# Next batch's tokens turned by DMA transposes; query products and row sums as 64-row pieces in the side streams

## The chip, the core and the metric

One Trainium2 chip, one of its cores. A core has TensorE (PE, matrix products into PSUM), VectorE (DVE), ScalarE (ACT), GpSimd (POOL) and SyncE (SP, which here only issues DMAs), each with its own instruction queue; they meet through semaphores. The metric is the device time of one execution of the whole program, in microseconds (us), median of the runs.

## The reference, cut to what matters

```python
x  = L0_attn_x                       # (16, 1024, 256)
xn = _layernorm(x)                   # over the 256 features
# attention, 16 heads of 16 features, query = key = value
q      = einsum('bnhd,hed->bnhe', xn.reshape(B, N, 16, 16), Wq)
attn   = softmax(einsum('bnhe,bmhe->bhnm', q, q) / NORM)
s      = einsum('bhnm,bmhe->bnhe', attn, q).reshape(B, N, D) @ Wp.T + bp
# feed-forward with a spike count
h      = square(relu(xn @ W_fc.T))   # 1024 hidden features
y      = h @ W_proj.T
g      = silu(spike_count(y, steps=5) / 5)
out    = x + s * g
```

## The kernel before

The 16 batches run one after the other. Within a batch of 1024 tokens the spine is attention: the scores of four heads for 128 keys and 512 queries are two **tiles** (two matmuls of 49 rows each, side by side in the array's upper and lower 64 rows, L695), ScalarE takes the exponential of a tile (128x1024, L868), and four column-tiled fp32 matmuls add the products with the values and the sums of the weights into the bank `acc` (L668). There are 128 tiles in a batch, and two PSUM buffers for scores, so tile n+2 waits for the exponential of tile n.

TensorE's program is written out by hand in 40 **turns** (`TURNS`, from `BLOCKS`: 32 turns of three tiles, 8 of four; counted here from 0 to 39). A turn is: sums of tiles seven back (`LAG`), two score tiles, **side work**, the third score tile, and in a turn of four more side work and the fourth tile.

The side work is the rest of the layer. A group is what fills one of the three spare banks `aux`: `fc` (16 a batch, one 128-feature slice of the hidden layer for 512 tokens), `y` (4), `proj` (4), and for the next batch `xt` (4: tokens turned so that features lie on partitions), `q` (4: query products) and `c` (2: sums of the squared queries of each head). An fp32 value is kept as two fp16 halves, so a product is three fp16 matmuls. `fc`, `y` and `proj` groups are cut into pieces of 64 rows. Two streams of pieces, rows 0 to 63 and rows 64 to 127, run at the same time in the two halves of the array; a group is done by one stream in its half of the contraction, and by the other stream one group later, into the same bank. The later stream's first piece of a group waits for the earlier stream's last (`half_ready`, L598). A bank is taken only when VectorE has emptied it of its former group (`bank_free`, L746). In this text a **column step** is the time of one pair of pieces 256 columns wide; an `fc` piece counts two.

`streams` lists the groups of both streams in the four stretches of a batch (turns 0 to 8, 9 to 17, 18 to 30, 31 to 39), and `slot_starts` deals them to turns, group by group, in shares of 3 for a turn of three tiles and 4 for a turn of four. `xt`, `q` and `c` groups stand outside the streams: they are whole 128-row groups put at the end of a turn's side work (`PLAIN`; `whole_group` from L602).

What surrounds them: VectorE normalises the next batch in place in `x_tok` (L906), TensorE turns it (L637), VectorE splits the result into `xn_t` (L945, L952) and empties `fc` groups in two steps, `r` (L978) and `h_t` (L984), and `q` groups in two, `q_hi` (L919) and `q_lo` (L921). GpSimd squares `r` and writes the low half of `h_t` (L1244, L1247), for which the `y` groups wait. SP stores queries and loads them again as the next batch's `key_stack` and `query_stack`. The first batch's own `xt`, `q` and `c` are made ahead of the loop. A second way through the program (`exact`) is taken only when a bound on the values is broken; it isn't taken here.

Of the kernel before, what the change touches and what calls it, by code (L numbers as in the profile page):

```python
# [19 lines left out]
ALU = mybir.AluOpType  # L20
# [23 lines left out]
SHARE = [3, 4, 3, 3, 3]  # L44
# [55 lines left out]
TAIL = [(PROJ, k) for k in range(2, 4)]  # L100

BANK = {FC: [k % KF % 3 for k in range(16)], Y: [1, 2, 1, 2], PROJ: [2, 0, 2, 0], XT: [0, 0, 2, 0], Q: [0, 2, 2, 1], C: [1, 0]}
TERMS = ((0, 0), (0, 1), (1, 0))
PIECES = {FC: 6, Y: 48, PROJ: 12}
COLUMNS = {FC: 2, Y: 1, PROJ: 1}
PLAIN = [(XT, 2, 0, 0), (XT, 3, 1, 0), (Q, 0, 1, -1), (Q, 1, 3, 0), (Q, 2, 3, -1), (Q, 3, 5, 0), (C, 0, 5, -1), (C, 1, 7, 0)]
# [14 lines left out]
def bank_of(kind, k, first):  # L123

    return (k + 2) % 3 if first and kind == FC and k < KF else BANK[kind][k]

# [6 lines left out]
def streams(first, last):  # L133
# [8 lines left out]
    return [(early, [12] * len(early[0])), (second, [60, 48]),  # L142
            ([[(0, FC, k) for k in range(9, 16)] + [(0, PROJ, 0), (0, PROJ, 1)], [(0, FC, k) for k in range(8, 16)] + [(0, PROJ, 0)]], [12] * 9),
            ([[(0, Y, 2), None if last else (1, FC, 0), (0, Y, 3)], [(0, PROJ, 1), (0, Y, 3), (0, Y, 2)]], [60, 48])]


def slot_starts(begin, end, lengths):


    share = [SHARE[i % len(BLOCKS)] for i in range(begin, end)]  # L150
    at, slot, starts = 0, begin, []
    for n, length in enumerate(lengths):
        upto = max(slot + 1, begin + round((at + length) / sum(lengths) * (end - begin)))
        own = share[slot - begin:upto - begin]
        starts += [(at + length * sum(own[:i]) / sum(own), slot + i) for i in range(upto - slot)]
        at, slot = at + length, upto
    return starts


def plan(first, last, exact):  # L160
# [4 lines left out]
    for n, (pair, lengths) in enumerate(streams(first, last)):  # L165
        if not pair[0]:
            continue
        starts = slot_starts(begins[n], begins[n + 1], lengths)
# [12 lines left out]
        for at, rows, group, i in sorted(pieces):  # L181
# [3 lines left out]
            later = group in opened or any(other[0] < at - COLUMNS[kind] * i for other in own if other[1] != rows)  # L185
            if exact:
# [6 lines left out]
        if last:  # L193
            continue
        whole = []
        if n == 1:
            whole = [(XT, k, (6 if first else 10) + k) for k in range(2)]
        if n == 2:
            at = [[index for start, index in starts if 12 * half - 1e-6 <= start < 12 * half + 12 - 1e-6] for half in range(9)]
            whole = [(kind, k, at[half][which]) for kind, k, half, which in PLAIN]  # L200
        for kind, k, slot in whole:
            if not (exact and kind == C):
                slots[slot].append((1, kind, k, None, 0, True, True))
                ends[(1, kind, k)] = slot + 0.98
# [16 lines left out]
class Signals:  # L221


    def __init__(self, sem, way):
# [9 lines left out]
        self.xnt_set = sem(f"{way}_xnt_set")  # L234
        self.y_set = sem(f"{way}_y_set")
# [32 lines left out]
        self.stack_in = [sem(f"{way}_stack_in{g}") for g in range(NG)]  # L268
        self.half_done = {kind: sem(f"{way}_half_{kind}") for kind in PIECES}
# [3 lines left out]
def build(nc, x, wq_t, wq_e, wp_s, bp, wfc_t, wfc_rows, wproj_t, consts, q_scratch, c_scratch, q_own_scratch,  # L273
# [6 lines left out]
    with ctx:  # L280
# [16 lines left out]
        head_sum = sb("head_sum", [P, KD, H], BF16)  # L297
# [49 lines left out]

        q_own = q_store[:, :, :].rearrange("p t d -> p (t d)").rearrange("p (k n) -> p k n", k=KD)
# [72 lines left out]
        def _(sp):  # L421
# [14 lines left out]
            def run(s, exact):  # L436
                stack_loads = 16 * (4 if exact else 14)

                def load_x(b):
                    wait_apart(sp, s.pe_done[XT], b * 4)  # L440
# [58 lines left out]
                def load_checks():  # L499

                    sp.wait_ge(s.pe_done[XT], B * 4)
                    sp.wait_ge(s.vones_set, B * 4)
                    sp.dma_start(fc_rows[:, :, :], wfc_rows.rearrange("(k p) d -> p k d", p=P)).then_inc(checks_in, 16)
# [17 lines left out]
                load_x(1)  # L521
# [3 lines left out]
                def body(b, parity, first, last):  # L525
# [32 lines left out]
        def _(pe):  # L558
            def run(s, exact):
# [6 lines left out]
                def half_piece(b, parity, kind, k, rows, i, begins, ends, bank):  # L566
# [8 lines left out]
                    half = k // 2  # L575
                    if kind == Y:
# [21 lines left out]
                def half_ready(b, kind, k):  # L598

                    return s.half_done[kind], b * COUNT[kind] + (k + 1 - (AHEAD if kind == FC else 0))  # L600

                def whole_group(b, parity, kind, k, bank):  # L602
# [43 lines left out]
                    else:  # L646
                        pe.wait_ge(s.sq_set, b * 4 + (2 * k + 2))
                        for chunk in range(KD):
                            ins = nc.tensor.matmul(bank[0:H, :], head_sum[:, chunk, :], q_sq[:, chunk, k * HALF:(k + 1) * HALF],  # L649
# [63 lines left out]
                pe.wait_ge(w_set, 4)  # L713
# [20 lines left out]
                def body(b, parity, first, last):  # L734
# [11 lines left out]
                    def bank_free(group):  # L746

                        offset, kind, k = group
                        bank = bank_of(kind, k, first and offset == 0)
# [5 lines left out]
                    def side(piece):  # L755
# [7 lines left out]
                        bank = aux[bank_of(kind, k, first and offset == 0)]  # L763
# [53 lines left out]
        def _(act):  # L817
            def run(s, exact):
                def x_hi(k, bank):
                    chunk, half = k % 2, k // 2  # L820
                    act.wait_ge(s.pe_done[XT], k + 1)
                    nc.scalar.activation(xn_t16[0][:, 0, chunk, half * HALF:(half + 1) * HALF], bank[:, :], ACT.Copy,
# [498 lines left out]
```

## Time and profile before

| | us |
|---|---|
| median of 3 runs | 2478.75 |
| the runs | 2477.44, 2478.75, 2481.17 |
| span of the profiled execution | 2478.1 |
| one batch in the middle of it | 150.3 to 150.5 |
| TensorE busy | 2409.4 (97%) |
| ScalarE busy | 1998.7 (81%) |
| VectorE busy | 1525.2 (62%) |
| GpSimd busy | 728.3 (29%) |

The profiled execution's span, from its first to its last instruction, is within 0.7 us of the median of the runs. Busy shares are averages over the span; a TensorE instruction's recorded time overlaps the next one's, so the path is read from the starts. "Idle before" names what ended an engine's wait.

### The profile page before, as it was taken

The page shows a single profiled execution, that of the slowest core. Times are in us where ns is not written, and L with a number is a line of the kernel's source. Part 1 is how long each engine was busy: PE and PEld are TensorE (multiplying, and loading weights), DVE is VectorE, ACT ScalarE, POOL GpSimd, SP SyncE. Part 2 cuts the span into 40 slices and gives each one's busy share as a digit, 9 for nine tenths or more (in the row PEclk, how much of TensorE's full clock was granted, in tenths as well). Part 3 has the DMA queues.
Part 4 walks back from the last instruction along what each step waited for, and adds up shares of the span by engine and source line. Part 5 has one row for each costly group of instructions (what it writes and reads, how often), then busy time and mean ns, then how long its engine had stood idle before and what let it go on. Part 6 is the DMA issues. An engine that isn't in the chain of part 4 may idle for free.

```text
span 2478.1 us, 67896 instructions
## 1 busy us (share of the span) xinstructions
PE 2409.4 (97%) x25556; PEld 1007.1 (41%) x25556; DVE 1525.2 (62%) x2579; ACT 1998.7 (81%) x2123; POOL 728.3 (29%) x681
## 2 busy tenths in 40 slices
PE   6999999999999999999999999999999999999996
PEld 2434344443444434344343444434444343443343
DVE  7356665566555676565666655665566765656664
ACT  3878888888888888888888888888888888888785
POOL 5123322233322233222333222333222332223420
PEclk8999999999999999999999999999999999999999
DMA  5021120201203011030211202112020110302100
GB/s 144 11 61 45 37 86 19 75 32 53 69 19 88 33 46 61 27 96 19 58 48 39 84 19 74 32 56 68 18 88 35 46 61 26 97 19 59 65 19 27
DMA packets 61645, 127.60 MB, mean 51 GB/s; under 512 B 15889, under 2 KB 17170, under 8 KB 58898
## 3 DMA queue, kind: packets, MB, share of 16 engines
q1 hardware_dynamic: 61042, 122.86, 15.9%
q8 instruction: 215, 3.52, 0.6%
q14 instruction: 100, 0.82, 0.1%
q10 hardware_dynamic: 288, 0.39, 0.1%
HBM read 89.11 MB, written 34.08 MB: 50 GB/s over the span
## 4 chain that ended last, share of the span: by engine, by line
PE 94%; DVE 2%; ACT 2%; issue 1%; DMA 0%; ACTq 0%; SPq 0%; POOL 0%; DVEq 0%; POOLq 0%
PE acc L668 39%; PE scores L695 22%; PE aux L581 14%; PE aux L572 13%; PE aux L587 2%; PE aux L563 2%; ACT e L868 2%; PE aux L637 2%; PE aux L649 1%; DMA q_scratch<-q_lo 0%; DVE cnt L996 0%; DMA const<-consts 0%; DVE h_t L984 0%; DVE acc_t L1030 0%; DVE r L978 0%
## 5 line engine op out<-in xcount | busy, mean ns | idle before, releaser
L868 ACT ACTIVATE e<-scores 128x1024 f32<-128x1024 f32 x2048 | 1956.7, 1025 | 427.5 <-PE scores L695 424.7
L668 PE MATMUL acc<-e,v_ones 128*32 128x512 f32 (+1 forms) x10240 | 1015.5, 514 | 7.3 <-issue 4.1
L695 PE MATMUL scores<-query_stack,key_stack 49*128 49x512 f16 x4096 | 693.0, 382 | 20.4 <-ACT e L868 16.1
L1244 POOL TENSOR_TENSOR r_squared<-r 128x512 f32<-128x512 f32 x256 | 268.6, 1049 | 902.3 <-DVE r L978 883.8
L668 PEld LDWEIGHTS acc<-e,v_ones 128*32 128x32 f32 x10240 | 267.5, 109 | 476.8 <-issue 356.7
L572 PE MATMUL aux<-xn_t,w_fc 64*128 64x512 f16 x3024 | 452.2, 377 | 2.7 <-DVE y_sb L959 1.8
L581 PE MATMUL aux<-w_proj,h_t 64*128 64x256 f16 x6144 | 436.0, 269 | 0.0
L695 PEld LDWEIGHTS scores<-query_stack,key_stack 49*128 49x128 f16 x4096 | 157.9, 94 | 593.6 <-ACT e L868 513.4
L581 PEld LDWEIGHTS aux<-w_proj,h_t 64*128 64x128 f16 x6144 | 333.3, 94 | 98.9
L1247 POOL TENSOR_TENSOR h_t<-r_squared,h_t 128x512 f16<-128x512 f32 x256 | 308.9, 1207 | 37.3 <-POOL r_squared L1244 1.7
L1009 DVE STREAM_TRANSPOSE acc_t<-acc 128x512 f32<-128x512 f32 x128 | 91.4, 714 | 309.4 <-PE acc L668 307.2
L572 PEld LDWEIGHTS aux<-xn_t,w_fc 64*128 64x128 f16 x3024 | 170.4, 95 | 166.7 <-issue 2.7
L996 DVE SCALAR_TENSOR_TENSOR cnt<-y_sb,cnt 128x512 f32<-128x512 f32 x256 | 224.3, 876 | 7.7
L978 DVE TENSOR_SCALAR r<-aux 128x512 f32<-128x512 f32 x254 | 173.1, 681 | 62.2 <-PE aux L572 61.3
L1232 POOL COPY v_ones<-x_tok 128x512 f32<-128x512 f32 x64 | 39.6, 621 | 574.7 <-PE acc L668 574.7
L984 DVE SCALAR_TENSOR_TENSOR h_t<-aux,r 128x512 f16<-128x512 f32 x256 | 177.0, 692 | 32.9 <-ACT r L846 6.5
L959 DVE TENSOR_SCALAR y_sb<-aux 128x512 f32<-128x512 f32 x64 | 41.2, 686 | 190.2 <-PE aux L581 190.2
L587 PE MATMUL aux<-w_p,res 64*128 64x256 f16 x1488 | 142.1, 269 | 0.0
L587 PEld LDWEIGHTS aux<-w_p,res 64*128 64x128 f16 x1488 | 106.4, 94 | 23.2
L1226 POOL TENSOR_TENSOR q_sq<-q_hi 128x512 bf16<-128x512 f16 x64 | 66.6, 1041 | 160.7 <-DVE q_hi L919 160.7
L919 DVE TENSOR_SCALAR q_hi<-aux 128x512 f16<-128x512 f32 x64 | 43.6, 682 | 101.9 <-PE aux L563 101.9
L945 DVE TENSOR_SCALAR xn_t<-aux 128x512 f16<-128x512 f32 x60 | 41.5, 691 | 91.8 <-PE aux L637 91.8
(74 smaller groups left out, 1064.6 us busy)
## 6 DMA issues: line engine op xcount, KB each, us to landing
key_stack<-q_scratch SPq DMA_DIRECT2D x381, 64.0 KB
query_stack<-q_scratch SPq DMA_DIRECT2D x381, 64.0 KB
x_tok<-x SPq DMA_DIRECT2D x16, 1024.0 KB, 4.9
x_out<-x SPq DMA_DIRECT2D x32, 512.0 KB, 3.8
out<-x_out SPq DMA_DIRECT2D x31, 512.0 KB, 2.7
q_scratch<-q_hi SPq DMA_DIRECT2D x32, 256.0 KB
q_scratch<-q_lo SPq DMA_DIRECT2D x32, 256.0 KB
query_stack<-c_scratch SPq DMA_DIRECT2D x128, 4.0 KB
```

Source lines behind the costliest of these rows:

```text
L572: return nc.tensor.matmul(bank[:, :], w_fc16[here, x, part, f * P:(f + 1) * P], xn_t16[parity][here, y, part, half * HALF:(half + 1) * HAL ...
L581: return nc.tensor.matmul(bank[:, t * D:(t + 1) * D], h_t16[here, x, f, col:col + P], w_proj16[here, y, f, :], start=begins and i == 0, st ...
L587: return nc.tensor.matmul(bank[:, t * D:(t + 1) * D], res16[here, x, half, pair, col:col + P], w_p16[here, y, pair, :], start=begins and i ...
L668: ins = nc.tensor.matmul(acc[STRIP * n:STRIP * (n + 1), cols], v_ones[:, j, G * g + n, :], e[:, tile, n % 2, cols], start=j == 0 and low = ...
L695: return nc.tensor.matmul(bank, key_stack[base:base + 49, at, j * P:(j + 1) * P], query_stack[base:base + 49, at, half * HALF:(half + 1) * ...
L868: nc.scalar.activation(e[:, tile % NE, :, :], scores[tile % 2][:, :, :], ACT.Exp, scale=4.0 if exact else SCORE_SCALE).then_inc(s.exp_done, 1)
L978: nc.vector.tensor_scalar(r[:, k % 2, :], bank[:, :], 0.0, 1.0 if exact else HS ** 0.5 / (XS * WS), ALU.max, ALU.mult).then_inc(s.relu_set, 1)
L984: nc.vector.scalar_tensor_tensor(h_t16[:, 0, k % KF, :], bank[:, :], HS ** 0.5 / (XS * WS), r[:, k % 2, :], ALU.mult, ALU.mult).then_inc(s ...
L996: nc.vector.scalar_tensor_tensor(cnt[:, k, :], y_sb[:, k % 2, :], thresholds[n], cnt[:, k, :], ALU.is_ge, ALU.add).then_inc(s.cnt_link, 1)
L1009: nc.vector.transpose(acc_t[:, :, :].rearrange("p c r -> p (c r)"), acc[:, :]).then_inc(s.acct_set, 1)
L1244: nc.gpsimd.tensor_tensor(r_squared[:, :], tile, tile, ALU.mult).then_inc(s.rsq_set, 1)
L1247: nc.gpsimd.tensor_tensor(h_t16[:, 1, f, :], r_squared[:, :], h_t16[:, 0, f, :], ALU.subtract).then_inc(s.h_set, 1)
```

## The change

Batch b+1's tokens, for b from 0 to 14:

- After VectorE has normalised them, GpSimd splits them into two fp16 halves (`split_x`, four times two instructions of 128x512) in `x16`, the memory of `q_store`, which the ordinary way doesn't use before its end. The factor 1024 that fp16 needs is now in the normalisation (`inv_std`) and taken out again where the sums are split (`RS / XS`).
- SP issues eight DMA transposes (`turn_x`), each 128x512 fp16, straight into `xn_t`. They stand in SP's queue after the load of the batch after (`load_x`) and ahead of the store and load of the output halves. TensorE's 16 transposes a batch and VectorE's 8 splits a batch are gone, for the loop's batches; the first batch is still turned by TensorE.
- `q` and `c` groups are now pieces (3 and 2 for each stream) and stand in the third stretch's streams, one after each `fc` group (`QUERIES`). The matrix of the row sums is widened with zeros to 128 columns.
- `slot_starts` deals a whole stretch at once, in shares of 13 and 20, without regard for where a group ends. Banks are renumbered to suit.

```diff
-SHARE = [3, 4, 3, 3, 3]
+SHARE = [13, 20, 13, 13, 13]
+QUERIES = [(1, Q, 0), (1, Q, 1), (1, Q, 2), (1, Q, 3), (1, C, 0), (1, C, 1)]
-PIECES = {FC: 6, Y: 48, PROJ: 12}
+PIECES = {FC: 6, Y: 48, PROJ: 12, Q: 3, C: 2}
...
-            ([[(0, FC, k) for k in range(9, 16)] + [(0, PROJ, 0), (0, PROJ, 1)], [(0, FC, k) for k in range(8, 16)] + [(0, PROJ, 0)]], [12] * 9),
+    third = [(0, FC, k) for k in range(9, 16)]
+    if not last:
+        third = [group for pair in zip(third, QUERIES) for group in pair] + third[len(QUERIES):]
+    third.append((0, PROJ, 0))
+    return [(early, 12 * len(early[0])), (second, 108),
+            ([third + [(0, PROJ, 1)], [(0, FC, 8)] + third], 108 if last else 140),
...
     share = [SHARE[i % len(BLOCKS)] for i in range(begin, end)]
+    return [(length * sum(share[:i]) / sum(share), begin + i) for i in range(end - begin)]
...
+                def turn_x(b, parity):
+                    wait_apart(sp, s.pe_done[FC], (b - 1) * 16)
+                    for k in range(KD * NH):
+                        chunk, half = k % 2, k // 2
+                        tiles = slice(4 * half, 4 * half + 4)
+                        wait_apart(sp, s.x16_set, (b - 1) * 4 + (2 * half + 2))
+                        for part in range(2):
+                            sp.dma_start_transpose(
+                                xn_t16[parity][:, part, chunk, half * HALF:(half + 1) * HALF].rearrange("p (t n) -> p t n", t=4),
+                                x16[:, part, chunk, tiles, :].rearrange("p t f -> p (t f)")).then_inc(s.xt_in[k], 16)
...
                     if not last and not first:
                         load_x(b + 1)
+                    if not last and not exact:
+                        turn_x(b + 1, 1 - parity)
...
+                    if kind == Q:
+                        chunk = k % 2
+                        if begins and i == 0:
+                            pe.wait_ge(s.xt_in[k], b * 32)
...
+                def split_x(b, i):
+                    tiles = slice(2 * i, 2 * i + 2)
+                    own = x_tok[:, tiles, :].rearrange("p t (c f) -> p c t f", c=KD)
+                    wait_apart(pool, s.xn_set, b * 8 + (2 * i + 2))
+                    nc.gpsimd.tensor_copy(x16[:, 0, :, tiles, :], own).then_inc(s.x16hi_set, 1)
+                    pool.wait_ge(s.x16hi_set, (b - 1) * 4 + (i + 1))
+                    nc.gpsimd.tensor_tensor(x16[:, 1, :, tiles, :], own, x16[:, 0, :, tiles, :], ALU.subtract).then_inc(s.x16_set, 1)
...
+                            tasks += [((3.5 if first else 9.5) + (0.6 if first else 0.8) * i, split_x, (b + 1, i)) for i in range(4)]
```

**TensorE, side work of turn 19 in the loop.** Before: `fc` 10 (bank 2) beside `fc` 9 (bank 1), then a whole `xt` group.

```order
L572 MATMUL aux2<-xn_t1,w_fc 128x512
L572 MATMUL aux1<-xn_t1,w_fc 128x512
...
L572 MATMUL aux2<-xn_t1,w_fc 128x512
L572 MATMUL aux1<-xn_t1,w_fc 128x512
L751 REGISTER_ALU
L637 MATMUL aux0<-const,x_tok 128x128 x4
L383 REGISTER_ALU
L695 MATMUL scores1<-query_stack,key_stack 128x512 x2
```

After: the last pair with `fc` 8 (bank 0), three pairs of `q` 0 (bank 2) beside `fc` 9 (bank 1), then `fc` 10, which takes bank 0.

```order
L592 MATMUL aux1<-xn_t1,w_fc 128x512
L592 MATMUL aux0<-xn_t1,w_fc 128x512
L599 ISA
L600 MATMUL aux2<-xn_t0,w_q16 128x512
L592 MATMUL aux1<-xn_t1,w_fc 128x512
...
L783 REGISTER_ALU
L592 MATMUL aux0<-xn_t1,w_fc 128x512
L592 MATMUL aux1<-xn_t1,w_fc 128x512
L384 REGISTER_ALU
L727 MATMUL scores1<-query_stack,key_stack 128x512 x2
```

The `xt` group has left the turn, `q` 0 has come in, and `fc` 8 ends and `fc` 10 begins in one and the same bank within one piece of side work, three pairs apart.

**GpSimd, first batch.** Before, after the inverse deviation come the squares of `fc` 5, 6 and 7 (the rows with `r_squared` and `h_t`), without anything between.

```order
L1219 TENSOR_TENSOR rstd<-var_eps,minus_half 128x8 [waits bounded_veps_set]
L1244 TENSOR_TENSOR r_squared<-r 128x512 [waits bounded_h_set,bounded_relu_set]
L1247 TENSOR_TENSOR h_t<-r_squared,h_t 128x512 [waits bounded_rsq_set,bounded_hhi_set]
```

After, the stretch between the squares of `fc` 6 and of `fc` 7:

```order
L1290 TENSOR_TENSOR h_t<-r_squared,h_t 128x512 [waits bounded_rsq_set,bounded_hhi_set]
L1260 CAST q_store<-x_tok 128x2x256 [waits bounded_xn_set]
L1262 TENSOR_TENSOR q_store<-x_tok,q_store 128x2x256 [waits bounded_x16hi_set]
L1260 CAST q_store<-x_tok 128x2x256 [waits bounded_xn_set]
L1262 TENSOR_TENSOR q_store<-x_tok,q_store 128x2x256 [waits bounded_x16hi_set]
L1260 CAST q_store<-x_tok 128x2x256 [waits bounded_xn_set]
L1262 TENSOR_TENSOR q_store<-x_tok,q_store 128x2x256 [waits bounded_x16hi_set]
L1287 TENSOR_TENSOR r_squared<-r 128x512 [waits bounded_h_set,bounded_relu_set]
```

Three of the four splits now stand ahead of the square of `fc` 7 (the first stands ahead of that of `fc` 6).

## Rows read from the trace of the kernel before

**Rows 1.** The page: busy us (share) xinstructions; then the chain's shares

```profile
PE 2409.4 (97%) x25556; PEld 1007.1 (41%) x25556; DVE 1525.2 (62%) x2579; ACT 1998.7 (81%) x2123; POOL 728.3 (29%) x681
...
PE 94%; DVE 2%; ACT 2%; issue 1%; DMA 0%; ACTq 0%; SPq 0%; POOL 0%; DVEq 0%; POOLq 0%
```

**Rows 2.** Timeline of PE, turn 24's side work: start, us, engine, line, what

```profile
1190.43 1.46 PE L572 MATMUL aux<-xn_t,w_fc 64*128 64x512 f16 x12
1191.73 0.38 PE L695 MATMUL scores<-query_stack,key_stack 49*128 49x512 f16 x2
```

**Rows 3.** Timeline of PE, a whole turn of three tiles with eleven column steps

```profile
1240.54 1.50 PE L668 MATMUL acc<-e,v_ones 128*32 128x256 f32 x16
1241.97 0.61 PE L695 MATMUL scores<-query_stack,key_stack 49*128 49x512 f16 x4
1242.41 1.37 PE L581 MATMUL aux<-w_proj,h_t 64*128 64x256 f16 x22
...
1243.93 1.50 PE L668 MATMUL acc<-e,v_ones 128*32 128x512 f32 x16
```

**Rows 4.** Timeline of PE, turn 16, four tiles, and the next turn's start

```profile
1157.17 1.92 PE L668 MATMUL acc<-e,v_ones 128*32 128x512 f32 x16
...
1159.47 1.04 PE L581 MATMUL aux<-w_proj,h_t 64*128 64x256 f16 x16
1160.53 0.39 PE L695 MATMUL scores<-query_stack,key_stack 49*128 49x512 f16 x2
...
1161.77 0.64 PE L668 MATMUL acc<-e,v_ones 128*32 128x512 f32 x4
```

**Rows 5.** Timeline of PE, around an `xt` group

```profile
1135.96 1.37 PE L581 MATMUL aux<-w_proj,h_t 64*128 64x256 f16 x22
1137.25 0.66 PE L637 MATMUL aux<-const,x_tok 128*128 128x128 f32 x4
1137.84 0.39 PE L695 MATMUL scores<-query_stack,key_stack 49*128 49x512 f16 x2
```

**Rows 6.** Timeline of PE, around a `q` group

```profile
1174.76 0.81 PE L572 MATMUL aux<-xn_t,w_fc 64*128 64x512 f16 x6
1175.50 0.82 PE L563 MATMUL aux<-xn_t,w_q 128*128 128x512 f16 x3
1176.26 0.39 PE L695 MATMUL scores<-query_stack,key_stack 49*128 49x512 f16 x2
```

**Rows 7.** Waits of PE, whole span: us in total, times, longest us

```profile
PE scores L695 <- ACT e L868: 16.1, 38, 0.9
```

**Rows 8.** Timeline of DVE, emptying the `fc` group of Rows 2

```profile
1191.96 0.69 DVE L978 TENSOR_SCALAR r<-aux 128x512 f32<-128x512 f32 x1 [0.81 <-PE aux L572]
1192.76 0.69 DVE L984 SCALAR_TENSOR_TENSOR h_t<-aux,r 128x512 f16<-128x512 f32 x1
```

**Rows 9.** Timeline of POOL, first batch, squares of `fc` 7

```profile
63.71 1.04 POOL L1244 TENSOR_TENSOR r_squared<-r 128x512 f32<-128x512 f32 x1 [2.12 <-DVE r L978]
64.89 1.16 POOL L1247 TENSOR_TENSOR h_t<-r_squared,h_t 128x512 f16<-128x512 f32 x1
```

**Rows 10.** Timeline of DVE, turn 11, last tiles of the next batch normalised

```profile
1139.28 0.73 DVE L906 TENSOR_SCALAR x_tok<-x_tok,mean_var,rstd 128x256 f32<-128x256 f32 x2
```

**Rows 11.** DMA issues: KB each, median us from issue to landing

```profile
x_out<-x SPq DMA_DIRECT2D x32, 512.0 KB, 3.8
out<-x_out SPq DMA_DIRECT2D x31, 512.0 KB, 2.7
...
c_scratch<-c_row SPq DMA_DIRECT2D x16, 32.0 KB, 2.0
...
bound_scratch<-used_most SPq DMA_DIRECT2D x1, 0.5 KB, 8.2
```

**Rows 12.** Timeline of POOL: inverse deviation, once a batch, here batches 7 and 15

```profile
979.72 1.67 POOL L1219 TENSOR_TENSOR rstd<-var_eps,minus_half 128x8 f32<-128x8 f32 x1
...
2183.51 1.67 POOL L1219 TENSOR_TENSOR rstd<-var_eps,minus_half 128x8 f32<-128x8 f32 x1
```

More of the change, by code:

```diff
@@ L120, in prep_bank, with bank_of @@
     return n % 3
-def bank_of(kind, k, first):
-    return (k + 2) % 3 if first and kind == FC and k < KF else BANK[kind][k]
+def bank_of(kind, k, first, last):
+    if kind == FC and first and k < KF:
+        return (k + 2) % 3
+    return k % KF % 3 if kind == FC and last else BANK[kind][k]
 def stretches(first, last):
@@ L164, in plan @@
     begins = stretches(first, last)
-    for n, (pair, lengths) in enumerate(streams(first, last)):
+    for n, (pair, length) in enumerate(streams(first, last)):
         if not pair[0]:
             continue
-        starts = slot_starts(begins[n], begins[n + 1], lengths)
+        starts = slot_starts(begins[n], begins[n + 1], length)
         pieces = []
@@ L192, in plan @@
                 ends[group] = slot + 0.99
[L193 to L204, printed above, removed]
+        if exact and not last and n == 1:
+            for k in range(4):
+                slot = (6 if first else 10) + k
+                slots[slot].append((1, XT, k, None, 0, True, True))
+                ends[(1, XT, k)] = slot + 0.998
     if exact:
@@ L268, in __init__ @@
         self.stack_in = [sem(f"{way}_stack_in{g}") for g in range(NG)]
+        self.xt_in = [sem(f"{way}_xt_in{k}") for k in range(KD * NH)]
         self.half_done = {kind: sem(f"{way}_half_{kind}") for kind in PIECES}
@@ L575, in half_piece @@
                     half = k // 2
+                    if kind == Q:
+                        chunk = k % 2
+                        if begins and i == 0:
+                            pe.wait_ge(s.xt_in[k], b * 32)
+                        return nc.tensor.matmul(bank[:, :], w_q16[here, x, chunk, :],
+                                                xn_t16[parity][here, y, chunk, half * HALF:(half + 1) * HALF],
+                                                start=begins and i == 0, stop=ends and i == 2)
+                    if kind == C:
+                        if begins and i == 0:
+                            pe.wait_ge(s.sq_set, b * 4 + (2 * k + 2))
+                        return nc.tensor.matmul(bank[:, :], head_sum[here, i, :], q_sq[here, i, k * HALF:(k + 1) * HALF],
+                                                start=begins and i == 0, stop=ends and i == 1)
                     if kind == Y:
@@ L748, in bank_free @@
                         offset, kind, k = group
-                        bank = bank_of(kind, k, first and offset == 0)
+                        bank = bank_of(kind, k, first and offset == 0, last)
                         before, of, which = holder[bank]
@@ L762, in side @@
                             bank_free(piece[:3])
-                        bank = aux[bank_of(kind, k, first and offset == 0)]
+                        bank = aux[bank_of(kind, k, first and offset == 0, last)]
                         if rows is None:
@@ L1140, in body @@
                     for (offset, kind, k), at in ends.items():
-                        bank = aux[bank_of(kind, k, first and offset == 0)]
+                        bank = aux[bank_of(kind, k, first and offset == 0, last)]
                         if kind == FC:
```

80 lines of the change are left out of this document (43 added, 37 removed).

## The prediction

> **What bounds the kernel now.** First the page's busy shares and the chain: TensorE is busy for 97% of the span and holds 94% of the chain that ended last, ScalarE 2%, DMA nothing [rows 1]. Then TensorE's timeline, turn by turn. In a turn of three tiles with eleven column steps the sums start at 1240.54, the next turn's at 1243.93: 3.39 us [rows 3]. Twelve 512-column pieces, which are twelve steps, take 1190.43 to 1191.73, so a step is 1.30 / 12 = 0.108 us [rows 2]; eleven are 1.19, and what is fixed in such a turn is 3.39 - 1.19 = 2.20. A turn of four tiles takes 1161.77 - 1157.17 = 4.60 with fourteen steps [rows 4]. In its first part eight steps (sixteen `y` pieces from 1159.47) end at 1159.47 + 8 x 0.108 = 1160.33, but the third score tile starts at 1160.53: it waits 0.20 for the exponential two tiles back. The starts of sums give the same 4.60 for the turns of four that hold 12, 14 and 15 steps: while ScalarE is what ends that wait, a step more or less there is free. In turns of three a step costs its full 0.108. The direct waits on ScalarE that the waits view shows are 16.1 us, 38 of them [rows 7]; the short ones, as the 0.20 above, are covered by the recorded ends of matmuls. A batch takes (2183.51 - 979.72) / 8 = 150.47 us [rows 12], and whatever takes time from or gives time to TensorE's queue is the term to sum. Nothing is summed against the averages.
>
> **What is taken away, a batch.** (1) Four `xt` groups. The eleven steps before one start at 1135.96 and end by 1137.15; the group and its two changes of array shape reach to the scores' start at 1137.84: 0.69 [rows 5]. Four are -2.76. (2) Four `q` groups lose their shape changes. Six pieces from 1174.76 end at 1175.41; the group reaches to 1176.26, 0.85, of which six steps are 0.65 [rows 6]. The 0.20 is saved, times four -0.80; the two `c` groups make the same two changes, -0.40. The steps themselves stay. (3) VectorE loses eight splits; it isn't the bound and TensorE waited for none of them, so that is 0.
>
> **What is dealt otherwise.** I counted steps turn by turn from both programs: turns of three hold 361 before and 338 after, turns of four 105 and 130. So 23 x 0.108 = -2.48. The eight turns of four now hold sixteen or seventeen; fixed work is 4.60 - 14 x 0.108 - 0.20 = 2.89, plus 16 x 0.108 = 4.62, to 4.78 where nine pieces in the first part leave one half of the array a piece short: +0.02 to +0.18, I take +0.11 each, +0.9. One turn of three with six steps (turn 29) was bound by ScalarE and loses that wait, about -0.4. Together -2.0. Gains so far: 2.76 + 0.80 + 0.40 + 2.0 = 6.0 a batch.
>
> **What is added: banks handed over in the middle of side work.** In turn 24 the last `fc` piece ends its issue at 1191.73, VectorE reads the bank from 1191.96, and `h_t` ends at 1192.76 + 0.69 = 1193.45 [rows 2, 8]: the bank is free 1.72 us after the last pair. Before, what took it was always at least a turn's sums and scores away. Now four times a batch the bank is wanted again in the same piece of side work: `fc` 8 to `fc` 10 (turn 19), `q` 1 to `fc` 12 (turn 22), `fc` 12 to `c` 0 (turn 25), each after three pairs (0.65), and `fc` 13 to `c` 1 (turn 26), after two pairs (0.43). TensorE's queue is in order, so scores and sums stand behind the wait, and ScalarE behind them. That is 3 x (1.72 - 0.65) + (1.72 - 0.43) = 4.5, and with 0.05 each for the semaphore (`r` to `h_t`, with a wait between, shows 0.11 [rows 8]) +4.7. Bounds: 0 if the idle TensorE were made up for later, which [rows 1] excludes at 97% busy; up to 6 if VectorE is at another task when the group ends. I take 4.7.
>
> **A wait of the second stream.** A group's end now falls in the middle of side work, so the other stream's first piece of that group comes one pair (0.217) after the piece it waits for. A 512-column piece is recorded for 0.38 us [rows 2]; seen then plus the same 0.05, it holds the stream back 0.38 + 0.05 - 0.22 = 0.21. There are eight such places a batch (six `fc`, two `proj`), as counted from the program, so 0 to +1.7; the trace of before has no such wait, and a late stream can partly overlap the scores that follow, so I take +1.3.
>
> **A batch in the middle:** -6.0 + 4.7 + 1.3 = 0.0.
>
> **GpSimd and the first batch.** A split is a copy and a subtraction of 128x512, near the 1.04 and 1.16 of the squares [rows 9]: 2.2 us, 8.8 a batch on an engine that is 29% busy [rows 1]; in the middle batches they lie in turns 10 to 12, where it has no square to make. In the first batch three splits stand ahead of `fc` 7's square: that ended at 64.89 + 1.16 = 66.05 [rows 9], and would end 6.6 later. `y` 0 wants it at about 67.3 by my count of turns, so TensorE stands 3 to 5.5 us, once; less the gains there I take +2. The last batch has no `xt` to lose and eight fuller turns of four: +0.5.
>
> **The transposes.** They read what GpSimd has split: the last tiles are normalised by 1140.0 [rows 10], so the splits end near 1142.6, the first half's near 1138. `q` 0 opens in turn 19, at about 1171, `q` 3 in turn 24, at about 1189. Eight transfers of 128 KB have 51 us: hidden if each takes under 6.3 us in series. The trace has no transpose. Nearest by size: 3.8 and 2.7 us for 512 KB, 2.0 for 32 KB; farthest: 8.2 us for 0.5 KB written to DRAM in four-byte pieces [rows 11]. By the first the eight take 16 to 30 us; by the last 65.6 us, 14.6 too many in each batch. I take the first, 0, as nearest in size and piece. SP's issues ahead of the output's store and load are hidden: those landed tens of us before use.
>
> The Trainium skill (Advanced Engine Details and Errata, X-Bar Transpose (TRN2)) says that transposing DMAs run about as fast as plain ones; by that the term is 0 too. No run here shows it yet.
>
> **Sum.** 2478.75 + 15 x 0.0 + 2 + 0.5 = 2481.25, **2481 us**. The profiled execution (2478.1) stands for the median.
>
> **Rivals.**
> - *The second stream's wait costs nothing*, because TensorE sees its own matmuls' end earlier than the recorded 0.38: -1.3 x 15 = -20, 2461. For it: recorded ends are modelled. Against: no row shows an earlier release.
> - *No wait at the banks either*: only the gains, -6.0 x 15 + 2.5, 2391. For it only that VectorE is 62% busy; against it, the 1.72 us are VectorE's own two instructions.
> - *Slower: every wait in the middle of side work stops the weight loads that run ahead.* Twenty-odd such waits (bank, half, transposed data, squares) stand there now, where before they mostly stood at a burst's edge. If each costs a weight load's 0.1 more: +2 x 15, 2510. It decides from about 0.02 each. Against: turn 16 holds such a wait in its middle [rows 4] and lasts no longer than the turns of four with other counts.
> - *Slower: transposes late.* Up to 14.6 x 15, 2700; it decides above 6.3 us each.
> - *The change doesn't even out the turns*: excluded, the counted steps show it does.
>
> **How the numbers follow.** Chances: the sum 0.52 (2470 to 2492), second stream free 0.15, banks free 0.06, weight loads 0.17, late transposes 0.10. The range leaves out the banks' case and the late transposes (0.16) and ends at the two others: 2460 to 2510. A measurement of this kernel can tell about 0.2% (5 us) from no change. Faster by more: 0.15 + 0.06 and 0.05 of the sum's lower end, 0.26. Slower by more: 0.17 + 0.10 and 0.15 of its upper end, 0.42. Within: 0.32.
>
> **What would show it.** Right: turns of three with ten steps at 3.27 to 3.30; turns 19, 22 and 25 near 4.3 and turn 26 near 6.0, with PE's wait there on `h_t` or `q_lo`; GpSimd's `fc` 7 in the first batch 6 to 7 us later, with a wait of `y` behind it; eight transposes landed by turn 19 to 24 with no wait of `q` for a DMA. Wrong: a batch more than 1.5 us from 150.5; waits of PE for a DMA; no wait at the banks.

## The result and the profile after

| | before | after |
|---|---|---|
| median of 4 runs, us | 2479.54 | 2492.18 |
| the runs | 2477.44 to 2481.17 | 2489.97 to 2494.47 |
| span of the profiled execution | 2478.1 | 2492.2 |

The ratio is 1.0053, with a 95% interval of 1.0039 to 1.0068: the changed kernel is 0.5% slower. That is inside the range of 2460 to 2510, on the side that had 0.42; the point, 2481, is 11 us short.

First the page, as [rows 1] (busy us, share, instructions; the chain's shares):

```profile
PE 2374.4 (95%) x25556; PEld 994.2 (40%) x25556; DVE 1471.1 (59%) x2460; ACT 1994.4 (80%) x2123; POOL 852.7 (34%) x801
...
PE 91%; DVE 5%; issue 1%; POOL 1%; DMA 0%; ACT 0%; ACTq 0%; SPq 0%; DVEq 0%; POOLq 0%
```

TensorE is busy for 35 us less and the program lasts 14 us longer: its work went, and waits came. The chain says for whom: VectorE from 2 to 5%. The waits of PE over the whole span name the places (us in total, times, longest), as [rows 7]:

```profile
PE aux L606 <- DVE h_t L1014: 31.9, 28, 1.3
...
PE aux L592 <- DVE h_t L1014: 11.2, 16, 0.7
PE aux L592 <- DVE q_lo L955: 9.3, 14, 0.7
PE aux L613 <- POOL h_t L1290: 5.4, 1, 5.4
PE scores L727 <- ACT e L900: 5.3, 8, 0.9
...
PE aux L592 <- DVE c_row L962: 3.4, 1, 3.4
```

In each of the 14 middle batches a piece of `c` (L606) waits for `h_t` twice, a piece of `fc` (L592) once for `h_t` and once for `q_lo`; the waits for ScalarE fell from 38 to 8. PE waits for no DMA. The transposing transfers, as [rows 11] (issues, median us to landing):

```profile
xn_t<-q_store SPq DMA_TRANSPOSE x120, 2.5
```

One hand-over, in turn 19 of a middle batch, on the timeline of PE and DVE (start us, us, engine, line, what), is read with [rows 2, 8]:

```profile
1176.78 0.39 PE L592 MATMUL aux<-xn_t,w_fc 64*128 64x512 f16 x1
1176.78 0.39 PE L600 MATMUL aux<-xn_t,w_q 64*128 64x512 f16 x1
1176.79 0.69 DVE L1008 TENSOR_SCALAR r<-aux 128x512 f32<-128x512 f32 x1 [4.38 <-PE aux L592]
...
1177.22 0.38 PE L592 MATMUL aux<-xn_t,w_fc 64*128 64x512 f16 x1
...
1177.58 0.69 DVE L1014 SCALAR_TENSOR_TENSOR h_t<-aux,r 128x512 f16<-128x512 f32 x1
1178.33 0.39 PE L592 MATMUL aux<-xn_t,w_fc 64*128 64x512 f16 x2 [0.73 <-DVE h_t L1014]
1178.56 0.38 PE L727 MATMUL scores<-query_stack,key_stack 49*128 49x512 f16 x2
```

`fc` 8 ends, three pairs follow, then `fc` 10 stands until `h_t` ends at 1177.58 + 0.69 = 1178.27, and the scores behind it with it.

The second stream's wait shows in the starts of turns 2 to 6 of the same batch. Turns 2 and 4 hold ten column steps, 3 and 5 twelve; the first stream ends a group in the middle of 2 (`fc` 3) and 3 (`fc` 4), not in 4 and 5.

```profile
1112.64 1.50 PE L700 MATMUL acc<-e,v_ones 128*32 128x512 f32 x16
...
1116.13 1.50 PE L700 MATMUL acc<-e,v_ones 128*32 128x256 f32 x16
1119.84 1.50 PE L700 MATMUL acc<-e,v_ones 128*32 128x512 f32 x16
1123.10 1.50 PE L700 MATMUL acc<-e,v_ones 128*32 128x256 f32 x16
1126.58 1.92 PE L700 MATMUL acc<-e,v_ones 128*32 128x512 f32 x16
```

Turn 2 lasts 3.49 and turn 4 3.26; turn 3 lasts 3.71 and turn 5 3.48. The wait is 0.23 both times.

I then compared the starts of sums, turn by turn. The difference of the two spans:

| stretch | before | after | difference |
|---|---|---|---|
| start to the first sums | 49.61 | 48.25 | -1.4 |
| first batch | 144.50 | 151.68 | +7.2 |
| middle batches 1, 3, ... 13 | 7 x 150.33 | 7 x 150.34 | +0.1 |
| middle batches 2, 4, ... 14 | 7 x 150.57 | 7 x 151.09 | +3.6 |
| last batch, to the last store's issue | 170.09 | 171.63 | +1.5 |
| from there to the end | 7.6 | 10.7 | +3.1 |
| sum | 2478.1 | 2492.2 | +14.1 |

The stretch ahead of the first sums is 47.8 to 53.1 us long in the ten profiles of this document, so its -1.4 says little about the change. (Before, the granted clock is 0.50 from 44.5 to 51.3; after, it is 1.00 from 38.2 on.)

So the forecast that a middle batch sums to zero holds, and the loss lies elsewhere: half of it in the first batch. There the timelines of POOL and PE show, with [rows 9]:

```profile
62.73 1.16 POOL L1262 TENSOR_TENSOR q_store<-x_tok,q_store 128x512 f16<-128x512 f32 x1
63.84 0.67 POOL L1260 CAST q_store<-x_tok 128x512 f16<-128x512 f32 x1
64.59 1.16 POOL L1262 TENSOR_TENSOR q_store<-x_tok,q_store 128x512 f16<-128x512 f32 x1
65.69 0.61 POOL L1260 CAST q_store<-x_tok 128x512 f16<-128x512 f32 x1
66.38 1.36 POOL L1262 TENSOR_TENSOR q_store<-x_tok,q_store 128x512 f16<-128x512 f32 x1
67.71 1.03 POOL L1287 TENSOR_TENSOR r_squared<-r 128x512 f32<-128x512 f32 x1
68.88 1.15 POOL L1290 TENSOR_TENSOR h_t<-r_squared,h_t 128x512 f16<-128x512 f32 x1
70.09 1.03 PE L613 MATMUL aux<-w_proj,h_t 64*128 64x256 f16 x7 [5.37 <-POOL h_t L1290]
```

`y` 0 stands 5.37 us in turn 6. The stand has a second price, in the view by stretches (window, its length, busy us and instructions of PE, PEld, DVE, ACT, POOL, then PE's granted clock, DMA share, GB/s):

```profile
64.70:70.10 5.40, 0.03 (x4) 0.01 (x2) 1.96 (x4) 1.35 (x2) 5.11 (x5) 0.89 0.48 99
70.10:72.00 1.90, 1.90 (x18) 1.35 (x20) 0.00 (x0) 0.41 (x1) 0.00 (x0) 0.50 0.41 84
72.00:74.00 2.00, 2.00 (x16) 0.66 (x16) 0.00 (x0) 1.53 (x2) 0.00 (x0) 0.50 0.58 117
74.00:76.00 2.00, 2.00 (x20) 0.41 (x14) 0.00 (x0) 0.11 (x1) 0.00 (x0) 0.56 0.41 88
76.00:80.00 4.00, 3.97 (x54) 2.02 (x52) 0.00 (x0) 3.45 (x4) 0.00 (x0) 1.00 0.36 126
```

After standing, TensorE runs at 0.50 of its clock, the 1.2 GHz level, until about 76. Turns 6 and 7 together cost 6.8 us more than before (15.72 against 8.89, although before each of the two still held an `xt` group). The first batch has another such place, which I hadn't seen. Its third stretch has other turns, and in turn 25 `fc` 15 takes the bank of `c` 0 in the same side work; VectorE empties that bank late, behind the spike count (`cnt`):

```profile
143.79 0.69 DVE L1026 SCALAR_TENSOR_TENSOR cnt<-y_sb,cnt 128x512 f32<-128x512 f32 x1
144.40 0.67 DVE L962 TENSOR_SCALAR c_row<-aux 16x512 f16<-16x512 f32 x1
...
145.13 1.03 PE L592 MATMUL aux<-xn_t,w_fc 64*128 64x512 f16 x4 [3.44 <-DVE c_row L962]
...
146.52 3.64 PE L700 MATMUL acc<-e,v_ones 128*32 128x512 f32 x16
```

Sixteen matmuls that elsewhere take 1.50 take 3.64 here: from 145.1 to 150.9 the clock is 0.50 again. TensorE stood at nearly this place before too, for another result of the same busy VectorE, and the clock was then 0.51 from 147.4 to 150.3:

```profile
147.43 2.79 PE L668 MATMUL acc<-e,v_ones 128*32 128x512 f32 x16 [3.15 <-DVE acc_t L1009]
```

So what is new is not the stand but its place, 0.3 us more of it, a longer slow stretch, and 1.36 us in turn 26 for which the profile names no cause. Turns 25 to 27 last 19.2 us, against 16.5 before. The remaining turns of the batch give 2.3 back.

The batches with even numbers are the second copy of the loop's body. In it VectorE stands 0.48 us between `r` and `h_t` of `fc` 12, though `r` has just ended; in the trace of before no middle batch has such a stop. First an odd batch, then the even one after it:

```profile
899.41 0.69 DVE L1014 SCALAR_TENSOR_TENSOR h_t<-aux,r 128x512 f16<-128x512 f32 x1
...
1050.13 0.69 DVE L1014 SCALAR_TENSOR_TENSOR h_t<-aux,r 128x512 f16<-128x512 f32 x1 [0.48 <-DVE r L1008]
```

The bank is wanted in that side work now, so turn 25 is 4.75 in place of 4.38 long. The other +0.1 is in turn 39, the last one before the loop's body starts again (some 3.7 against 3.28, a step that is there before too, at 0.3).

### The profile page after: what moved, and what is told of

The parts are those of the page before. It is cut to its first block, busy times and chain, and to the rows that moved or that the text cites. A ratio compares the mean times of both kernels' runs of the same rounds, so it can differ in the third digit from the quotient of the medians.

```text
span 2492.2 us, 68283 instructions
## 1 busy us (share of the span) xinstructions
PE 2374.4 (95%) x25556; PEld 994.2 (40%) x25556; DVE 1471.1 (59%) x2460; ACT 1994.4 (80%) x2123; POOL 852.7 (34%) x801
## 4 chain that ended last, share of the span: by engine, by line
PE 91%; DVE 5%; issue 1%; POOL 1%; DMA 0%; ACT 0%; ACTq 0%; SPq 0%; DVEq 0%; POOLq 0%
PE acc L700 39%; PE scores L727 21%; PE aux L613 14%; PE aux L592 13%; PE aux L619 3%; DVE r L1008 1%; DVE h_t L1014 1%; PE aux L600 1%; PE aux L606 1%; DVE q_lo L955 1%; DVE q_hi L953 0%; ACT e L900 0%; DMA q_scratch<-q_lo 0%; DVE x_tok L940 0%; DMA const<-consts 0%
## 5 line engine op out<-in xcount | busy, mean ns | idle before, releaser
L727 PE MATMUL scores<-query_stack,key_stack 49*128 49x512 f16 x4096 | 713.0, 381 | 6.8 <-ACT e L900 5.3
L592 PE MATMUL aux<-xn_t,w_fc 64*128 64x512 f16 x3024 | 525.6, 378 | 25.9 <-DVE h_t L1014 11.2
L592 PEld LDWEIGHTS aux<-xn_t,w_fc 64*128 64x128 f16 x3024 | 184.1, 94 | 228.1 <-PE aux L592 37.5
L619 PE MATMUL aux<-w_p,res 64*128 64x256 f16 x1488 | 157.8, 269 | 1.4 <-issue 1.4
L940 DVE TENSOR_SCALAR x_tok<-x_tok,mean_var,rstd 128x256 f32<-128x256 f32 x128 | 74.6, 626 | 54.2 <-POOL rstd L1250 54.2
L600 PE MATMUL aux<-xn_t,w_q 64*128 64x512 f16 x360 | 98.0, 376 | 0.8 <-DVE h_t L1014 0.8
L1069 DVE STREAM_TRANSPOSE res<-acc_t 128x512 f16<-128x512 f16 x128 | 83.5, 690 | 2.2
```

Source lines behind the costliest of these rows:

```text
L592: return nc.tensor.matmul(bank[:, :], w_fc16[here, x, part, f * P:(f + 1) * P], xn_t16[parity][here, y, part, half * HALF:(half + 1) * HAL ...
L600: return nc.tensor.matmul(bank[:, :], w_q16[here, x, chunk, :], xn_t16[parity][here, y, chunk, half * HALF:(half + 1) * HALF], start=begin ...
L619: return nc.tensor.matmul(bank[:, t * D:(t + 1) * D], res16[here, x, half, pair, col:col + P], w_p16[here, y, pair, :], start=begins and i ...
L727: return nc.tensor.matmul(bank, key_stack[base:base + 49, at, j * P:(j + 1) * P], query_stack[base:base + 49, at, half * HALF:(half + 1) * ...
```

## The experiments

Theory: a middle batch is a gain and a loss that happen to be equal. The gain is TensorE's own work and even turns, the loss is what VectorE needs to empty a bank wanted again in the same side work, and the second stream's wait. Rival: GpSimd's and the DMAs' new work slows the others, and the waits only show where TensorE would have lost time anyway. Each kernel ran beside the kernel before (2478.6 to 2479.1). The changed kernel did not run beside them, so "under the changed kernel" compares with its 2492.18 from above, where before was 2479.54. Lengths of middle batches are means of seven odd and seven even ones, as in the table.

**1. The first batch's splits later.** One number:

```diff
-tasks += [((3.5 if first else 9.5) + (0.6 if first else 0.8) * i, split_x, (b + 1, i)) for i in range(4)]
+tasks += [((7.0 if first else 9.5) + (0.6 if first else 0.8) * i, split_x, (b + 1, i)) for i in range(4)]
```

> The changed kernel, with GpSimd's four splits of the first batch's look-ahead placed behind the square of fc 7 instead of ahead of it. Theory (the first batch's +7 us is the queue order on GpSimd): the 5.4 us stand of y 0 in turn 6 goes, and the slow matmuls of turn 7 with it; 6 to 7 us less than the changed kernel's 2492.2, so 2485 to 2487, and the batches in the middle as before it at 150.3. Rival (the splits are only late for their own readers then, the transposes and q): the wait moves to q 0 of the first batch, and the time stays at 2491 to 2493.

Measured: 2484.78 us, 1.0022 of before (1.0013 to 1.0031), 7.4 us under the changed kernel. First batch 144.15 instead of 151.68, the middle ones as they were. The squares of `fc` 7 start at 62.82 and the splits behind them, and of the stand 0.50 is left (POOL, then PE):

```profile
62.82 1.04 POOL L1287 TENSOR_TENSOR r_squared<-r 128x512 f32<-128x512 f32 x1 [1.47 <-DVE r L1008]
...
65.21 0.61 PE L613 MATMUL aux<-w_proj,h_t 64*128 64x256 f16 x7 [0.50 <-POOL h_t L1290]
```

The first batch's loss is GpSimd's queue order. More than half of the +12.6 is this one number.

**2. The transposes alone.** The dealing, the whole `q` and `c` groups and their banks as before; only `xt` is done by GpSimd and the DMAs (the edit is shown against the kernel before):

```diff
-            whole = [(XT, k, (6 if first else 10) + k) for k in range(2)]
...
-PLAIN = [(XT, 2, 0, 0), (XT, 3, 1, 0), (Q, 0, 1, -1), (Q, 1, 3, 0), (Q, 2, 3, -1), (Q, 3, 5, 0), (C, 0, 5, -1), (C, 1, 7, 0)]
+PLAIN = [(Q, 0, 1, -1), (Q, 1, 3, 0), (Q, 2, 3, -1), (Q, 3, 5, 0), (C, 0, 5, -1), (C, 1, 7, 0)]
...
+                            pe.wait_ge(s.xt_in[k], b * 32)
```

> The kernel before, with the xt groups taken from TensorE and done by GpSimd's splits and the transposing transfers, and nothing else: old dealing, whole q and c groups at their old places. Theory (the gain of the xt groups is real, 2.76 a batch at most, and banks handed over in the middle of side work eat it in the changed kernel): a middle batch 147.6 to 148.1 (a part of the 2.76 falls where ScalarE ends the wait), the first batch still 6 us longer for GpSimd's splits; 2479.5 - 15 x 2.5 + 6 = 2448, 2443 to 2453. Rival (transfers or GpSimd's load slow the other engines, and that is what eats the gain): 2475 to 2492.

Measured: 2447.63, 0.9875 of before (0.986 to 0.989): 31 us gained. Middle batches 148.05 and 148.23 (odd, even): 2.3 of the 2.76 arrives. The four turns that held an `xt` group give 0.70, 0.65, 0.69 and, in turn 19, 0.30; there TensorE now waits 0.26 for ScalarE in each batch, 3.6 us of the 3.9 by which these waits grew (before: 16.1, 38):

```profile
PE scores L742 <- ACT e L915: 20.0, 53, 0.9
```

The rival falls: the GpSimd work and the transfers are all in this kernel, and it is faster by all that `xt` cost where TensorE sets the end. Not all of the 31 us is that, though. The middle batches give 32.4, the first one costs 5.6 (the stand of `y` 0 is here too, 6.0), and turn 0 of the last batch, where the program leaves the loop, is 3.48 us long instead of 8.05: before, TensorE stands 2.73 there with no cause in the profile and the clock is 0.50 behind it. In the ten profiles that turn lasts 3.5 to 8.5 us; what decides it is open.

**3. Even dealing too, where no `q` or `c` is.** Added to 2: the even dealing in the turns 0 to 17 and 31 to 39.

```diff
-    return [(early, [12] * len(early[0])), (second, [60, 48]),
+    return [(early, [12 * len(early[0])]), (second, [108]),
...
-            ([[(0, Y, 2), None if last else (1, FC, 0), (0, Y, 3)], [(0, PROJ, 1), (0, Y, 3), (0, Y, 2)]], [60, 48])]
+            ([[(0, Y, 2), None if last else (1, FC, 0), (0, Y, 3)], [(0, PROJ, 1), (0, Y, 3), (0, Y, 2)]], [108])]
```

> As transposes_only, and in addition the even dealing in the three stretches that hold no q and c (turns 0 to 17 and 31 to 39), with four of the eight places where a group ends in the middle of side work. Theory (the even dealing pays about as much as its second-stream waits of 0.2 cost): 0 to 0.4 us a batch under transposes_only, so 0 to 6 us less. Rival (the second stream's waits cost nothing, and even dealing is pure gain): 0.8 us a batch less, 12 us. Rival (waits in the middle of side work cost more than 0.2 each, weight loads with them): 0.5 a batch or more above transposes_only, 8 us more.

Measured: 2447.03, 0.9871 (0.9856 to 0.9886), the same as 2 within what can be told; middle batches 147.86 and 148.17, 0.1 to 0.2 less. Even turns and the four waits that they bring nearly cancel.

**4. The hand-overs taken apart.** Changed kernel, another order in turns 18 to 30, banks dealt round in that order:

```diff
-QUERIES = [(1, Q, 0), (1, Q, 1), (1, Q, 2), (1, Q, 3), (1, C, 0), (1, C, 1)]
+THIRD = [(1, Q, 0), (0, FC, 9), (1, Q, 1), (1, Q, 2), (0, FC, 10), (0, FC, 11), (1, Q, 3),
+         (0, FC, 12), (1, C, 0), (0, FC, 13), (0, FC, 14), (1, C, 1), (0, FC, 15)]
```

> The changed kernel with another order of the groups in turns 18 to 30 (q 0, fc 9, q 1, q 2, fc 10, fc 11, q 3, fc 12, c 0, fc 13, fc 14, c 1, fc 15) and its banks dealt round in that order, so that four of the five long hand-overs in the middle of side work fall on the edge of a turn or get another group between them; pieces, counts and splits stay. Theory (the hand-overs cost the 4.6 us a batch that the trace shows): counted through, 1.9 us a batch less; the first batch 1 more; 2492.2 - 27 = 2465, 2460 to 2470. Rival (the hand-overs only take time that TensorE would have lost at its next wait for ScalarE): 2489 to 2493.

Measured: 2455.95, 0.9911 (0.9896 to 0.9926), 36 us under the changed kernel, more than expected. Middle batches 148.13 and 148.49. Turn 25 falls from 4.38 to 3.26 and turn 26 from 6.09 to 4.81, turn 22 from 4.33 to 3.49; turn 19 still has its hand-over (4.38), and turn 21 gets one (5.59 for 4.77). The even batches lose their extra in turn 25 as well, which I had not counted: 7 x 0.4. VectorE's stop of 0.48 is gone with the old order. The 14 middle batches give 33.7 of the 36 us. The same pieces in another order: the loss is the hand-overs.

**5. The price of a hand-over.** The upper half of `h_t` made from `r` alone, the same numbers, so that an `fc` bank is free one VectorE instruction earlier:

```diff
-self.fc_taken = self.hhi_set if way == "bounded" else self.relu_set
+self.fc_taken = self.relu_set
...
-nc.vector.scalar_tensor_tensor(h_t16[:, 0, k % KF, :], bank[:, :], HS ** 0.5 / (XS * WS), r[:, k % 2, :],
-                               ALU.mult, ALU.mult).then_inc(s.hhi_set, 1)
+nc.vector.tensor_tensor(h_t16[:, 0, k % KF, :], r[:, k % 2, :], r[:, k % 2, :], ALU.mult).then_inc(s.hhi_set, 1)
```

> The changed kernel, but VectorE makes the upper half of h_t as r times r, from SBUF, and no longer reads the bank a second time (the same numbers), so that an fc bank is free when r is made, 0.7 us earlier. Splits, order, pieces and dealing stay. Theory (TensorE pays what VectorE needs to empty the bank at each hand-over in the middle of side work): turn 19 from 4.40 to 3.7, turn 25 from 4.38 to 3.7, turn 26 from 6.09 to 5.4, turn 22 stays at 4.33, since there it is q_lo that is waited for: 2.1 to 2.2 a batch, and 1.5 to 3 in the first and last together; 2492.2 - 33 = 2459, 2455 to 2464. The extra 0.4 of every second batch's turn 25, a stall between r and h_t, goes too: then 2456. Rival (what is waited for is the semaphore chain or the order of the queue, not VectorE's second read): 2490 to 2493. Rival (VectorE's operation with both operands in SBUF collides with GpSimd's, and is slower): part of the gain, 2465 to 2480.

Measured: 2472.93, 0.9976 (0.9967 to 0.9985), 19 us under the changed kernel, not 33. The theory's part came as counted: turns 19, 25 and 26 last 3.61, 3.62 and 5.33, which is 0.79, 0.76 and 0.77 less, turn 22 stays at 4.33, and odd and even batches come out equal (149.30 and 149.27); VectorE's stop in turn 25 is still there, but nobody waits for it. But the rival on SBUF was right as well. In turn 19 (POOL and DVE) and over the span (the line's view: ns min/median/max):

```profile
1171.00 1.04 POOL L1286 TENSOR_TENSOR r_squared<-r 128x512 f32<-128x512 f32 x1 [25.59 <-DVE r L1008]
1171.03 1.56 DVE L1014 TENSOR_TENSOR h_t<-r 128x512 f16<-128x512 f32 x1
```

```profile
L1014 DVE TENSOR_TENSOR h_t<-r x256: 678/1561/1624, 39.0 to 2401.2; 128x512 f16<-128x512 f32 x128
```

The same line was 680/692/693 when it read the bank. Reading SBUF twice, it needs 693 at the median of the 16 that GpSimd does nothing beside (678 at the least), and some 1560 beside GpSimd's square of the same `r`. VectorE falls behind, and turns 11 and 24 wait for it, 0.4 to 0.8 and 0.5: some 15 us over the middle batches. The first sums start late too, at 53.13 in place of 48.25; ahead of them TensorE's wait for VectorE's `fold_range` is 2.73 in place of 1.05. This fits the Trainium skill (SBUF — State Buffer, SBUF: two separate sides), by which a VectorE operation with two SBUF inputs and a GpSimd operation that reads SBUF exclude each other for a whole instruction: waiting out the square's 1.04 and then running for 0.68 would make 1.7, and the measured 1.56 is near it.

**6. The second stream's wait.** At the eight places the first stream's last piece, a low-order term of the product, is left out, and its semaphore given a piece earlier. The output lacks these terms.

```diff
+short = (kind, k) in ((FC, 3), (FC, 4), (FC, 7), (FC, 9), (FC, 11), (FC, 15), (PROJ, 0), (PROJ, 2)) and begins and not exact
+if short and i == PIECES[kind] - 1:
+    return
...
-if begins and i == PIECES[kind] - 1:
+if begins and i == PIECES[kind] - (2 if short else 1):
     ins.then_inc(s.half_done[kind], 1)
```

> The changed kernel; at the eight places a batch where a group ends in the middle of side work (fc 3, 4, 7, 9, 11, 15, proj 0, proj 2) the first stream's last piece of the group is left out (a low-order term of the product), and its semaphore is given by the piece before, so that the second stream finds it one pair earlier. All else stays. Theory (each of these places holds the second stream back by 0.2): counted by turn, 1.05 a batch less, since in some turns a fuller first stream then sets the end; 2492.2 - 16 = 2476, 2473 to 2480; turn 3 from 3.71 to 3.49 and turn 7 from 3.61 to 3.39. Rival (the second stream's wait costs nothing; with the fuller of the two streams setting a turn's length, which stays the second's): 2489 to 2494, turns 3 and 7 unchanged.

Measured: 2471.33, 0.9968 (0.9956 to 0.9981), 21 us under the changed kernel, more than the 12 to 19 expected; an odd middle batch 149.22 to 149.30, 1.05 to 1.12 less, as counted. The surplus isn't in the middle: 4.1 us come from the last batch, 2.8 of them from its turn 0 (see 2). Turn 3 went to 3.49, as expected. Turn 7 went to 3.50, not 3.39: there the shortened first stream was the longer one, so the 0.11 is a column step saved and the wait stays. The same holds for turn 29. In turns 2, 3, 6 and 28 the second stream has as many steps as the first had, or more, so nothing but the wait can have gone: 0.21, 0.22, 0.19 and 0.22. In turns 19 and 22 it stays hidden under the wait at the bank. Six places show, of eight: four measured together 0.84, and with the 0.23 by which turns 7 and 29 of the changed kernel each exceed their steps it is 1.3 a batch. The rival falls.

**7. and 8. What pays, together.** The seventh kernel: transposes and late splits; `q` and `c` as pieces in the order `q` 0, `fc` 9, `q` 1, `q` 2, `fc` 10, `q` 3, `fc` 11, `fc` 12, `c` 0, `fc` 13, `fc` 14, `c` 1, `fc` 15; the shares of each stretch chosen by counting the turns through; the old dealing, group by group, outside turns 18 to 30; and the larger part of a fuller turn's pieces ahead of its third tile.

```diff
-SHARE = [13, 20, 13, 13, 13]
+SPLIT = [[3, 4, 3, 3, 3], [13, 22, 13, 13, 14], [14, 21, 15, 15, 12], [13, 22, 13, 13, 14]]
...
-early = len(pieces) if length == 3 else len(pieces) * 3 // 5
+early = len(pieces) if length == 3 else len(pieces) * 2 // 3
```

> What the runs so far say pays, together: the transposes, late splits in the first batch, q and c as pieces in the order q 0, fc 9, q 1, q 2, fc 10, q 3, fc 11, fc 12, c 0, fc 13, fc 14, c 1, fc 15 with turns 18 to 30 dealt so that a short group's end meets the edge of a turn, old dealing (a group's end at a turn's edge) in the other turns, and two thirds instead of three fifths of a fuller turn's pieces ahead of its third score tile. Theory (each term is additive by turn): 146.3 a batch in the middle, 1.8 under order_apart's 148.1, and the first batch 6 under it; 2456 - 27 - 6 = 2423 at the best, 2436 if the larger share ahead of the third tile buys nothing; 2423 to 2440. Rival (the batch is bound by ScalarE from about 147.5 on): 2440 to 2448.

Measured: **2423.41**, 0.9774 (0.976 to 0.9787): 55 us under the kernel before, at the lower end of what was expected. How much each of these choices pays wasn't measured apart. Middle batches 146.4 to 146.5 and 146.8, so the rival by which ScalarE holds a batch at 147.5 falls; first batch 142.13. The busy shares, and what is left of the waits at banks:

```profile
PE 2344.1 (97%) x25556; PEld 992.6 (41%) x25556; DVE 1485.9 (61%) x2460; ACT 1991.0 (82%) x2123; POOL 854.0 (35%) x801
```

```profile
PE aux L604 <- DVE q_lo L959: 12.7, 15, 0.9
...
PE aux L596 <- DVE h_t L1018: 3.9, 4, 1.6
```

One hand-over a batch is still there: `q` 2, which takes the bank of `q` 0, stands 0.9 for `q_lo` in turn 21.

The eighth kernel is the seventh with `h_t` made as in 5.

> best_order with the upper half of h_t made from SBUF as in bank_from_relu. Theory: in this order no hand-over of an fc bank is waited for in a middle batch, so a middle batch stays the same within 0.1 us, and only the first batch gains, 2 us: 0 to 3 us under best_order. Rival (VectorE stalls, or collides with GpSimd): slower than best_order by 5 us or more.

Measured: 2468.14, 0.9966 (0.9952 to 0.9979): 45 us slower than the seventh. Its middle batches last 149.6. In a middle batch of this order nothing waited for an `fc` bank, so there was nothing to gain, while `h_t` again takes 1562 at the median: turns 29 and 11 are 1.4 and 0.95 longer, and `proj` pieces wait for VectorE:

```profile
PE aux L623 <- DVE c_row L966: 20.8, 14, 1.5
```

## Why the prediction was right, and where it wasn't

- **A middle batch, 0.0.** Right: 150.34 against 150.33 in the odd batches. That it is a sum of gains and losses, not of nothing, is shown by 2, 4, 5 and 6.
- ***Four `xt` groups, -2.76.*** Right. 2.3 was measured alone (2), but 0.39 of the missing 0.46 belongs to that kernel: without its group turn 19 holds six steps there, and ScalarE sets its end. In the changed kernel it holds ten, TensorE sets the end (3.27 plus the hand-over), and the group counts in full: 0.70, 0.65, 0.69 and 0.69, so 2.7.
- ***Banks, +4.7.*** From the turns' own lengths over what their steps would take (3.27 for ten steps in a turn of three, 4.79 for turn 26, as turn 21 with as many): turn 19 +1.13, turn 22 +1.06, turn 25 +1.11, turn 26 +1.30, 4.6 together. The size of one VectorE instruction in it is shown by 5, that the places make it by 4.
- ***The second stream, +1.3.*** 0.22 at a place, forecast 0.21; six places of eight show, since two lie under a bank's wait, and they make 1.3 (6). I had reached 1.3 by a discount, not by naming those two. The rival by which it is free (0.15) has fallen.
- ***Shape changes -1.2 and dealing -2.0.*** Not measured apart. What is left for them by difference is 0.0 + 2.7 - 4.6 - 1.3, so -3.2, as forecast. Outside turns 18 to 30, experiment 3 shows that even dealing is worth little once its waits are paid.
- ***Transposes, 0.*** Right: eight transfers run from 1146.09, the last issue ends at 1158.3, and `q` 0 opens at 1176.34. They land in 2.5 us at the median, 4.6 at the most, under the 6.3 that I had allowed; a plain store of 256 KB takes 2.4 in the same run. That VectorE's normalising instruction on average takes 626 ns instead of 429 while GpSimd splits did no harm in a middle batch.
- ***The first batch, +2.*** The step that failed: "less the gains there I take +2". The stand itself, 5.37, is inside the 3 to 5.5 given, though by two errors that cancel: the squares came 4.0 later, not 6.6, since GpSimd had 2.1 us of slack in [rows 9], and `y` wanted them at 64.7, not 67.3. What was left out is the slow clock behind the stand (turns 6 and 7 are 7.5 us shorter in 1, and only 4.9 of that is the stand), and the hand-over in turn 25, which exists only in this batch, with what lies around it: 2.7 more. +7.2 was measured. I counted hand-overs in a middle batch alone, though the first batch deals its groups to other turns.
- ***The last batch, +0.5.*** +1.5. About as much, 1.45, is in turns 18 and 19, where the same twelve pieces of `fc` stand for `y_sb` before and after, but run slowly only after (granted clock 0.50 from 2386.6 to 2390.0, against 1.00). First before, then after; the other turns of the batch about even out:

```profile
2377.08 1.47 PE L572 MATMUL aux<-xn_t,w_fc 64*128 64x512 f16 x12 [1.85 <-DVE y_sb L959]
...
2385.81 2.01 PE L592 MATMUL aux<-xn_t,w_fc 64*128 64x512 f16 x12 [1.88 <-DVE y_sb L989]
```

- ***Not in the sum at all:*** the even batches' +3.6 (most of it a small stop of VectorE that the trace of before doesn't have), -1.4 ahead of the first sums, and +3.1 behind the last store. Of the last I can only say that every kernel with the transposing transfers has it: 9.4 to 11.1 us from the last store's issue to the end, in nine profiles, against 7.6 before. Its cause stays open.
- ***Weight loads*** as a rival: the time fell on its side of the sum, but for another cause. No turn with a wait in its middle is longer than the wait explains.
- **The total.** The 11 us by which the point fell short don't come from the odd middle batches. By the spans, +5.2 were missing for the first batch, +3.6 for the even ones, +3.1 behind the last store and +1.0 for the last batch; -1.4 ahead of the first sums went the other way. That their sum stayed inside the range owes something to luck, since the range was drawn for the second stream and the weight loads.

## What to carry to other kernels

Work that is taken off a saturated engine pays only where that engine, not another, ends the turn; what is put in its place must be looked at for the waits it brings into the middle of a burst, since an in-order queue makes everything behind pay. With three banks and two streams, a bank comes back after the length of one group: a short group is safe only where it reaches over other work, and moving the same pieces by a few places was worth more (36 us) than all the evenness. Count first, last and repeated batches each on their own: a change that is near zero in the loop lost most of its time at the edges (10 of 14 us), and most of that went with one number.

## What I had not expected of the hardware

- VectorE with both inputs in SBUF beside GpSimd reading SBUF: 693 ns alone, some 1560 together (5), and 45 us in a kernel that was otherwise the fastest (8).
- Behind a stand of TensorE of 5.4 or 3.4 us the granted clock is 0.50 for some 6 us of work (70.1 to 76, 145.1 to 150.9). Behind one of 1.9 us it was so in the kernel after and not in the kernel before.
- VectorE stands 0.48 us at the same instruction in each even middle batch, seven of seven, though the `r` that it waits for ended just before; with the groups in another order (4, 7) the stop is gone. Its cause is open. In 5 it is there too and costs nothing, since no one waits for VectorE there.
